# A conv-attention block on eight cores: the calls of all five engines in a new order, with other filler products in TensorE's waits

### What does this kernel compute?

```python
B, C, H, W = (128, 512, 14, 14); HEADS = 4; DH = 128; RH = RW = 7; SCALE = DH ** (-0.5)

def dsconv(x, w_dw, w_pw):       # 3x3 depthwise, then a product over channels
    cin = x.shape[1]
    y = jax.lax.conv_general_dilated(x, w_dw, window_strides=(1, 1), padding=((1, 1), (1, 1)),
                                     dimension_numbers=('NCHW', 'OIHW', 'NCHW'), feature_group_count=cin)
    return jnp.einsum('bchw,oc->bohw', y, w_pw)

out = batchnorm(x, bn1_g, bn1_b, bn1_m, bn1_v)
qkv = dsconv(out, w_qkv_dw, w_qkv_pw)
q, k, v = jnp.split(qkv, 3, axis=1)
k = bilinear_to_7(k)                      # 14x14 -> 7x7: 49 keys for 196 queries
v = bilinear_to_7(v)
q, k, v = _to_heads(q, H, W), _to_heads(k, RH, RW), _to_heads(v, RH, RW)
attn = (jnp.einsum('bhid,bhjd->bhij', q, k) + bias) * SCALE
attn = jax.nn.softmax(attn, axis=-1)
o = jnp.einsum('bhij,bhjd->bhid', attn, v)
o = jnp.transpose(o, (0, 3, 1, 2)).reshape(x.shape[0], C, H, W)
o = dsconv(o, w_out_dw, w_out_pw)
out = o + x
residue = out
out = jax.nn.relu(batchnorm(out, bn2_g, bn2_b, bn2_m, bn2_v))
out = jnp.einsum('bchw,oc->bohw', out, w_mlp)
return out + residue
```

### What does the change do?

The calls on each engine stay the same and are put in another order, each engine for itself. The sizes, buffers and semaphores are untouched; the numbers that the waits compare with are made from the new order as the program is built. SyncE fetches `w_q` behind five raw pieces of the weights of v and out and two tiles of x, where it stood behind two pieces before. The list of TensorE has 31 calls of `busy` where it had 27: 9 to 17 now stand between the scores, turns and values of the first two pairs instead of behind `attend(0, 1)`, and three new ones stand just before the last MLP unit. Of unit 7, three `out_product` calls instead of two come before `mlp` of unit 6, and one instead of two comes behind it. The functions that are called are as before. The beginning of VectorE's list, up to its second `conv(2, 0, 1, ...)`, is as it was.

```diff
--- before.py
+++ after.py
@@ -510,25 +510,25 @@
                 done(product(to, "m", lambda s: h_hi[:, s, :], lambda s: h_lo[:, s, :], t, first), "MLP", u, t)
 
 
-            busy(0); busy(1); busy(2); busy(3); busy(4); conv_product(0, 2); busy(5); conv_product(0, 3); busy(6)
-            busy(7); busy(8); keys(0, 0); run(back, 0); run(scores, 0, 0, 2); keys(1, 0); run(back, 1)
-            run(scores, 1, 0, 2); run(turn, 0, 0, 2); values(0); attend(0, 0); values(1); attend(0, 1); busy(9)
-            busy(10); busy(11); busy(12); busy(13); busy(14); turn(1, 0); attend(1, 0); turn(1, 1); busy(15); busy(16)
-            busy(17); busy(18); busy(19); busy(20); busy(21); busy(22); busy(23); busy(24); busy(25); busy(26)
-            attend(1, 1); run(keys, 2, 0, 2); back(2, 0); values(2); run(back, 2, 1, 8); run(scores, 2, 0, 2)
-            values(3); run(scores, 3, 0, 2); out_product(0, 0); run(turn, 2, 0, 2); run(out_product, 0, 1, 3)
-            attend(2, 1); out_product(0, 3); out_product(1, 0); attend(2, 0); turn(3, 0); out_product(1, 1)
-            turn(3, 1); out_product(1, 2); attend(3, 1); run(mlp, 0, 0, 2); attend(3, 0); out_product(1, 3)
-            run(mlp, 0, 2, 4); run(keys, 3, 0, 2); run(mlp, 1, 0, 2); run(back, 3, 0, 2); mlp(1, 2)
-            run(back, 3, 2, 8); run(scores, 4, 0, 2); mlp(1, 3); values(4); run(out_product, 2); scores(5, 0)
-            run(turn, 4, 0, 2); scores(5, 1); out_product(3, 0); values(5); out_product(3, 1); attend(4, 1)
-            out_product(3, 2); attend(4, 0); turn(5, 0); out_product(3, 3); turn(5, 1); attend(5, 0); mlp(2, 0)
-            attend(5, 1); run(mlp, 2, 1, 4); run(keys, 4, 0, 2); run(back, 4, 0, 3); run(mlp, 3, 0, 2); back(4, 3)
-            mlp(3, 2); run(back, 4, 4, 8); run(scores, 6, 0, 2); values(6); scores(7, 0); values(7); turn(6, 0)
-            scores(7, 1); turn(6, 1); out_product(4, 0); attend(6, 1); run(out_product, 4, 1, 3); attend(6, 0)
-            run(turn, 7, 0, 2); attend(7, 0); mlp(3, 3); out_product(4, 3); attend(7, 1); run(out_product, 5)
-            run(mlp, 4); run(out_product, 6); run(mlp, 5); run(out_product, 7, 0, 2); run(mlp, 6)
-            run(out_product, 7, 2, 4); run(mlp, 7)
+            busy(0); busy(1); busy(2); busy(3); busy(4); run(conv_product, 0, 2, 4); busy(5); busy(6); busy(7)
+            busy(8); keys(0, 0); busy(9); run(back, 0); run(scores, 0, 0, 2); busy(10); keys(1, 0); busy(11)
+            run(back, 1); run(scores, 1, 0, 2); turn(0, 0); busy(12); turn(0, 1); busy(13); busy(14); values(0)
+            busy(15); attend(0, 0); busy(16); busy(17); values(1); attend(0, 1); busy(18); busy(19); busy(20)
+            run(turn, 1, 0, 2); busy(21); busy(22); attend(1, 0); busy(23); busy(24); busy(25); attend(1, 1); busy(26)
+            busy(27); run(keys, 2, 0, 2); values(2); run(back, 2, 0, 8); run(scores, 2, 0, 2); values(3)
+            run(scores, 3, 0, 2); run(out_product, 0, 0, 2); run(turn, 2, 0, 2); out_product(0, 2); attend(2, 1)
+            out_product(0, 3); run(out_product, 1, 0, 2); attend(2, 0); run(turn, 3, 0, 2); out_product(1, 2)
+            mlp(0, 0); attend(3, 1); mlp(0, 1); attend(3, 0); mlp(0, 2); out_product(1, 3); mlp(0, 3)
+            run(keys, 3, 0, 2); back(3, 0); run(mlp, 1, 0, 2); run(back, 3, 1, 3); mlp(1, 2); run(back, 3, 3, 8)
+            run(scores, 4, 0, 2); mlp(1, 3); values(4); run(out_product, 2, 0, 3); scores(5, 0); turn(4, 0)
+            out_product(2, 3); turn(4, 1); scores(5, 1); out_product(3, 0); attend(4, 1); values(5)
+            run(out_product, 3, 1, 4); attend(4, 0); turn(5, 0); mlp(2, 0); attend(5, 0); turn(5, 1)
+            run(mlp, 2, 1, 3); attend(5, 1); mlp(2, 3); run(keys, 4, 0, 2); run(back, 4, 0, 3); run(mlp, 3, 0, 3)
+            run(back, 4, 3, 8); run(scores, 6, 0, 2); values(6); run(scores, 7, 0, 2); run(turn, 6, 0, 2); values(7)
+            out_product(4, 0); attend(6, 1); out_product(4, 1); attend(6, 0); turn(7, 0); mlp(3, 3); turn(7, 1)
+            attend(7, 0); run(out_product, 4, 2, 4); out_product(5, 0); attend(7, 1); run(out_product, 5, 1, 4)
+            run(mlp, 4); run(out_product, 6); run(mlp, 5); run(out_product, 7, 0, 3); run(mlp, 6); out_product(7, 3)
+            busy(28); busy(29); busy(30); run(mlp, 7)
 
 
         @block.sync
@@ -581,18 +581,17 @@
 
             sp.dma_start(par[:, :], params).then_inc(params_in, 16)
 
-            run(load_x, 0); load_wk(); run(load_x, 1); load_raw(0); load_raw(1); load_wq(); run(load_x, 2, 0, 2)
-            load_raw(2); load_x(2, 2); load_raw(3); load_raw(4); load_raw(5); load_bias(); load_raw(6); load_x(2, 3)
-            load_raw(7); load_raw(8); load_raw(9); load_x(3, 0); load_raw(10); load_x(3, 1); load_raw(11)
-            run(load_res, 0, 0, 2); load_x(3, 2); run(load_res, 0, 2, 4); run(load_res, 1, 0, 2); load_x(3, 3)
-            run(load_res, 1, 2, 4); load_x(4, 0); run(store, 0, 0, 2); run(load_res, 2, 0, 2); store(0, 2)
-            load_x(4, 1); load_res(2, 2); store(0, 3); store(1, 0); load_res(2, 3); store(1, 1); run(load_x, 4, 2, 4)
-            load_res(3, 0); run(store, 1, 2, 4); run(load_res, 3, 1, 4); run(store, 2, 0, 2); load_res(4, 0)
-            run(store, 2, 2, 4); store(3, 0); load_res(4, 1); store(3, 1); load_res(4, 2); store(3, 2); load_res(4, 3)
-            run(load_res, 5, 0, 2); store(3, 3); run(load_res, 5, 2, 4); store(4, 0); load_res(6, 0)
-            run(store, 4, 1, 3); run(load_res, 6, 1, 3); store(4, 3); load_res(6, 3); run(store, 5, 0, 2)
-            load_res(7, 0); store(5, 2); store(6, 0); run(load_res, 7, 1, 3); store(5, 3); run(store, 6, 1, 4)
-            load_res(7, 3); run(store, 7)
+            run(load_x, 0); load_wk(); run(load_x, 1); load_bias(); load_raw(0); load_raw(1); load_raw(2); load_raw(3)
+            load_raw(4); run(load_x, 2, 0, 2); load_wq(); load_raw(5); load_x(2, 2); load_raw(6); load_x(2, 3)
+            load_raw(7); load_raw(8); load_raw(9); load_raw(10); load_x(3, 0); load_raw(11); run(load_x, 3, 1, 3)
+            run(load_res, 0); load_res(1, 0); load_x(3, 3); run(load_res, 1, 1, 3); store(0, 0); load_res(1, 3)
+            load_res(2, 0); load_x(4, 0); run(store, 0, 1, 4); load_x(4, 1); store(1, 0); run(load_res, 2, 1, 4)
+            load_x(4, 2); load_res(3, 0); store(1, 1); load_res(3, 1); load_x(4, 3); store(1, 2); load_res(3, 2)
+            store(1, 3); load_res(3, 3); run(store, 2); run(load_res, 4, 0, 3); store(3, 0); load_res(4, 3)
+            load_res(5, 0); run(store, 3, 1, 3); load_res(5, 1); store(3, 3); load_res(5, 2); store(4, 0)
+            load_res(5, 3); load_res(6, 0); run(store, 4, 1, 3); load_res(6, 1); store(4, 3); load_res(6, 2)
+            store(5, 0); load_res(6, 3); load_res(7, 0); store(5, 1); load_res(7, 1); store(5, 2); store(6, 0)
+            load_res(7, 2); store(5, 3); store(6, 1); load_res(7, 3); run(store, 6, 2, 4); run(store, 7)
 
             for k in range(2):
                 for t in range(T):
@@ -764,48 +763,48 @@
             act.wait_ge(bn_step, 1)
             nc.scalar.activation(bn_tmp[:, 1, :], bn_tmp[:, 0, :], ACT.Sqrt).then_inc(bn_sqrt, 1)
 
-            run(norm, 0, 0, 2); run(first_tap1, 0, 0, 2); run(norm, 0, 2, 4); run(norm, 1, 0, 2); high_weights(0)
-            run(first_tap1, 1, 0, 2); norm(1, 2); take_y(0, 0); high_weights(1); norm(1, 3); run(take_y, 0, 1, 4)
-            norm(2, 0); high_weights(2); run(first_tap1, 1, 2, 4); norm(2, 1); take_y(1, 0); high_yb(0); take_k(0, 0)
-            run(take_a, 0, 0, 2); take_y(1, 1); take_a(0, 2); high_weights(3); take_a(0, 3); run(first_tap1, 2, 0, 2)
-            take_k(1, 0); take_y(1, 2); take_a(1, 0); take_y(1, 3); run(take_a, 1, 1, 3); exp(0); take_a(1, 3)
-            high_weights(4); take_pt(0, 0); run(norm, 2, 2, 4); run(first_tap1, 2, 2, 4); take_pt(0, 1); high_yb(1)
-            take_v(0); run(take_y, 2, 0, 2); exp(1); take_pv(0, 0); take_v(1); take_pv(0, 1); high_weights(5)
-            take_pt(1, 0); take_pv(1, 0); run(first_tap2, 0, 0, 2); take_y(2, 2); high_weights(6); take_y(2, 3)
-            high_weights(7); take_pt(1, 1); high_weights(8); high_yb(2); high_weights(9); norm(3, 0); take_pv(1, 1)
-            norm(3, 1); run(take_k, 2, 0, 2); high_weights(10); run(first_tap2, 0, 2, 4); high2(0, 0); take_a(2, 0)
-            take_v(2); take_a(2, 1); high2(0, 1); run(take_a, 2, 2, 6); high_yb(3); run(take_a, 2, 6, 8)
-            high_weights(11); run(first_tap1, 3, 0, 2); run(high2, 0, 2, 4); take_v(3); exp(2); take_out(0, 0)
-            take_pt(2, 0); relu(0, 0); take_pt(2, 1); take_out(0, 1); take_pv(2, 1); highh(0, 0); exp(3); relu(0, 1)
-            run(take_out, 0, 2, 4); run(norm, 3, 2, 4); run(first_tap1, 3, 2, 4); take_out(1, 0); highh(0, 1)
-            relu(0, 2); take_pv(2, 0); take_pt(3, 0); take_out(1, 1); highh(0, 2); take_pt(3, 1); relu(0, 3)
-            relu(1, 0); highh(0, 3); run(take_y, 3, 0, 2); take_out(1, 2); take_pv(3, 1); take_pv(3, 0)
```

(124 more changed lines are left out.)

### What did one profiled run look like?

One profiled execution on the slowest core, in us unless ns is written; L12 is line 12 of the kernel. 1 busy time (PEld: TensorE's weight loads), 2 busy tenths in 40 slices (PEclk: granted clock), 3 DMA queues, 4 the chain that ended last, 5 costly groups with the idle time before them and its releaser, 6 DMA issues.

```text
span 337.2 us, 4931 instructions; the slowest of 8 cores (334.6 to 337.2 us)
## 1 busy us (share of the span) xinstructions
PE 313.5 (93%) x1722; PEld 276.4 (82%) x1722; DVE 273.5 (81%) x354; ACT 194.1 (58%) x345; POOL 228.7 (68%) x218
## 2 busy tenths in 40 slices
PE   5997978898999988899999999999999999999976
PEld 2557977555799877799899988989998899999965
DVE  4979989999999999999999999998743599960202
ACT  4376365744855379567654687766044777745230
POOL 6475766679493549985848798976177389898350
PEclk9999999999999999899999999999999999999989
...
DMA packets 17464, 25.14 MB, mean 75 GB/s; under 512 B 5694, under 2 KB 14112, under 8 KB 17184
## 3 DMA queue, kind: packets, MB, share of 16 engines
...
## 4 chain that ended last, share of the span: by engine, by line
PE 73%; ACT 6%; POOL 6%; issue 5%; DVE 5%; DMA 3%; POOLq 0%; SPq 0%; ACTq 0%; DVEq 0%
PE mm_ps L486 38%; PE att_ps L450 12%; PE mm_ps L433 7%; PE mm_ps L402 6%; PE mm_ps L417 5%; DVE conv_ps L841 4%; PE att_ps L474 3%; DMA res<-w_v 2%; POOL y_stage L940 2%; POOL y_stage L943 1%; PE mm_ps L463 1%; ACT z_sb L624 1%; ACT conv_ps L640 1%; DMA par<-params 1%; ACT y_sb L668 1%
## 5 line engine op out<-in xcount | busy, mean ns | idle before, releaser
L841 DVE SCALAR_TENSOR_TENSOR conv_ps<-o_pad,par,conv_ps 128x784 f32<-128x784 f32 (+1 forms) x140 | 110.3, 869 | 10.1 <-ACT conv_ps L648 9.7
L841 DVE SCALAR_TENSOR_TENSOR conv_ps<-x_pad,par,conv_ps 128x784 f32<-128x784 f32 x84 | 80.5, 1026 | 1.5 <-ACT conv_ps L640 1.3
L486 PE MATMUL mm_ps<-o_hi,wo_hi 128*128 128x392 f32 x128 | 45.8, 357 | 2.5 <-ACT z_sb L748 1.4
L486 PE MATMUL mm_ps<-h_hi,wm_hi 128*128 128x392 f32 x128 | 45.7, 357 | 2.0 <-POOL h_lo L981 2.0
L450 PE MATMUL att_ps<-a_sb,y_sb 128*98 128x196 f32 x256 | 44.3, 329 | 1.3 <-ACT a_sb L693 1.3
L486 PE MATMUL mm_ps<-h_hi,wm_lo 128*128 128x392 f32 x128 | 44.4, 347 | 0.0
L486 PE MATMUL mm_ps<-o_hi,wo_lo 128*128 128x392 f32 x128 | 44.3, 346 | 0.0
L486 PE MATMUL mm_ps<-h_lo,wm_hi 128*128 128x392 f32 x128 | 44.2, 346 | 0.0
L486 PE MATMUL mm_ps<-o_lo,wo_hi 128*128 128x392 f32 x128 | 44.2, 345 | 0.0
L450 PEld LDWEIGHTS att_ps<-a_sb,y_sb 128*98 128x98 f32 x256 | 41.8, 165 | 2.1 <-ACT a_sb L693 1.6
L981 POOL TENSOR_TENSOR h_lo<-z_sb,h_hi 128x392 fp32r<-128x392 f32 x32 | 32.5, 1030 | 11.5 <-ACT h_hi L743 11.4
...
## 6 DMA issues: line engine op xcount, KB each, us to landing
...
```

Of the source, the lines that this page charges most:

```text
L486: last = nc.tensor.matmul(to[:, 0:PAIR], w[name][:, at:at + P], r(s), start=(s == 0 and m == 0), stop=(s == T - 1 and m == 2))
L841: nc.vector.scalar_tensor_tensor(out=dst, in0=inner(pad, images, dy, dx, r0, rows), scalar=taps[:, 9 * t + step:9 * t + step + 1], in1=acc ...
```

### How long did it take before?

| | us |
|---|---|
| median of 3 runs | 338.69 (338.69 to 343.05) |
| the profiled execution: its own time | 338.96 |
| its span on the slowest core | 337.2 |
| spans of the eight cores | 334.6 to 337.2 |
| PE busy | 313.5 (93%) |
| DVE busy | 273.5 (81%) |
| POOL busy | 228.7 (68%) |
| ACT busy | 194.1 (58%) |

### What was expected?

The prediction took TensorE to bound the kernel from 83 us on, VectorE's convolution and GpSimd's bilinear steps before. Sum: 338.7 - 1 (start) - 2.5 (108 to 152) - 1 (end) + 1 (new waits) = about 335.2 us, range 330.5 to 340.5.

### What happened to the run time?

The kernel now needs 0.74% less time.

| | before | after |
|---|---|---|
| median, 20 runs each, us | 340.48 | 338.31 |
| lowest, us | 337.76 | 337.48 |
| ratio after / before | | 0.9926, 95% interval 0.9896 to 0.9955 |
| profiled execution: time, span of its slowest core, us | 338.96, 337.2 | 338.36, 336.6 |
| spans of its eight cores, us | 334.6 to 337.2 | 332.5 to 336.6 |

The account below looks back on a forecast made before the run.

Parts of the forecast that it names:

- new waits: Elsewhere in the kernel: waits that the new order makes were to add 1 us.
- TensorE to set the pace from 83 us on: From 83 us on TensorE bounds the kernel; useful products stay the same in number, only its idle time can be won.
- start, up to the keys at 83 us: Before 83 us, with the start of VectorE's list unchanged: at best about 1 us of its 2.4 us idle won.
- from there to the next keys: 108 to 152 us: 2 us of TensorE's 3.8 us idle time and perhaps 0.5 us of clock won.
- end: Last 39 matmuls: three fillers may keep the clock up, winning 1 us of 1.75; the wait itself hardly moves.
- Weights of q later and nine fillers roughly cancel: Before 83 us: nine fillers and later weights of q fall into TensorE's slack of 8.5 us and roughly cancel.

### Why was the prediction right in direction and too large?

**Main cause.** The kernel became 0.74% faster (medians 338.31 us against 340.48, ratio 0.9926, interval 0.9896 to 0.9955) by two gains on every core and a loss that strikes about a third of the cores at a time. First, in the new order of loads and calls ScalarE no longer waits 1.4 to 6.1 us for pieces of the weights ahead of the first taps that VectorE needs, so the first keys of four images start at 81.7 us instead of 83.2 (means of eight cores). Second, the way from these keys to the next ones is 65.4 us and not 66.8; 0.7 us of this is lost again behind them, where the way to the following keys is 67.4 us and not 66.8. Against that, the clock of TensorE now falls to 1.2 GHz at the first of these keys on some cores, whose 26 matmuls take 7.5 us and not 4.58: a loss of 3.0 us. The profiled execution has four such cores, with spans of 335.9 to 336.6 us, and four others of 332.5 to 333.8. Of 142 core spans of the kernel after, 52 are 335.3 to 337.2 us and the rest 332.4 to 334.3. That the 52 are cores with this fall is inferred from the one execution; with eight cores, one of the slower group sets nearly every time.

**The steps that failed.** The prediction put 1 us for new waits; on the cores that set the time the new wait at the keys cost 3.0 us by the clock. And it took TensorE to set the pace from 83 us on and so put 2.5 us of its idle time as gain, where 1.3 us came on cores without a fall. Its sum beside the measured one (us, read on the slowest core of before, which is then set against a core of after without the fall and against the slowest core of after):

| term | forecast | core without the fall | slowest core, with the fall |
|---|---|---|---|
| start, up to the keys at 83 us | -1 | -1.2 | -1.1 |
| from there to the next keys | -2.5 | -1.8 | +1.2 |
| behind them, up to the last wait | none | +0.4 | +0.9 |
| end | -1 | -1.6 | -1.6 |
| new waits | +1 | in the rows above | in the rows above |
| sum (spans: 337.2 to 333.0 and to 336.6) | -3.5 | -4.2 | -0.6 |

Of the 1.8 us in the second row, 0.5 is a fall of the clock at 140 us that only this core of before had. So the cores without the fall at the keys are about where the prediction put the kernel, partly by luck: its terms missed on both sides. The core that sets the time is not.

**Before 83 us: "at best about 1 us".** The prediction expected little here, as VectorE was busy for 60.6 of 63 us and the start of its list is unchanged. Right in direction, short in size: 1.5 us on the mean, 2.8 from the latest core of before to the latest of after. What it missed is that VectorE was kept waiting from outside. On the slowest core of before:

```profile
ACT wv_hi L754 <- DMA res<-w_v: 6.1, 2, 4.0
DVE conv_ps L841 <- ACT conv_ps L640: 2.1, 1, 2.1
PE mm_ps L402 <- POOL yb L951: 1.6, 1, 1.6
```

These are waits in us, how many, and the longest, between 12 and 36 us. They differ from core to core: VectorE's four-image convolution started at 34.0 to 37.2 us. In the kernel after it starts at 34.0 to 34.5 us on all eight. With the new order and the early fillers in their old places it starts at 34.0 to 34.6 us on all eight, which shows that the order does it and not the fillers. Moving only the first piece of weights behind the first taps, in the old order, moved the wait to the third piece (1.96 us) and won nothing; of the new order, the fetch of the pieces ahead of `w_q` and their later splitting on ScalarE are both left as candidates, and which of them does more was not tried.

The last of these three waits, TensorE's 1.6 us before the very first keys, had an effect of its own. Four cores of before had it, and on two of them (1 and 7) the clock fell: 0.61 and 0.64 in the stretch from 28 to 32 us, and 26 matmuls of these keys took 4.75 us and not 3.14. Core 1:

```profile
26.46 4.75 PE L402 MATMUL mm_ps<-yb,wk 128*128 128x98 f32 x26 [1.64 <-POOL yb L951]
```

These two are the cores whose four-image keys start last, at 84.7 and 84.5 us. In the run with one piece of weights moved, two cores stayed at 0.50 from 28 to 36 us behind the same wait; their four-image keys start at 87 us and their spans are 339.1 and 340.0 us. Of 28 spans of the kernel before that two later chips gave near full clock, five are 339.1 to 340.7 us. In the new order this wait is 0.5 us or less, all eight cores are at full clock from 24 to 36 us, and none of the 142 spans is above 337.2. This is the likely reason why the medians fell by 2.2 us and the two profiled spans by only 0.6; it is inferred, as no trace of a run of before at 340 to 343 us was kept.

**"Weights of q later and nine fillers roughly cancel".** The late arrival of `w_q` did no harm: the products with it start at 28.3 to 28.9 us on the cores of after, where they started at 28.8 to 32.0 before. The fillers did not cancel. With the new order and no fillers at the end, the kernel took 365.0 us with the early fillers at their new places and 363.14 with them at their old ones, the clock being at 0.81 on most cores in both.

**108 to 152 us: 2.5 us forecast.** Too much. The wrong step is the first sentence of the prediction, that TensorE bounds the kernel from 83 us on. Up to the next keys at 150 us the chain of waits on an undisturbed core of before runs through VectorE's convolution and GpSimd's bilinear steps; TensorE's idle time there is a result, not a reserve:

```profile
126.90 11.50 DVE conv_ps L841 x13
```

What the order won is 1.3 us. On one core of each, 0.4 us of it lies ahead of this convolution, which starts 43.6 us behind the first keys before and 43.2 after, and 0.9 between its start and the next keys (23.2 us and 22.2): ScalarE's copy and GpSimd's bilinear steps follow VectorE's last taps sooner. GpSimd on such a core of before, and then on such a one of after:

```profile
141.59 1.04 POOL L976 TENSOR_TENSOR res<-z_sb,res 128x392 f32<-128x392 f32 x1
142.94 1.72 POOL L940 TENSOR_TENSOR y_stage<-y_stage,par 128x784 f32<-128x784 f32 x1 [0.30 <-ACT y_sb L668]
146.59 1.73 POOL L940 TENSOR_TENSOR y_stage<-y_stage,par 128x784 f32<-128x784 f32 x1 [0.22 <-ACT y_sb L668]
```
```profile
140.14 1.73 POOL L938 TENSOR_TENSOR y_stage<-y_stage,par 128x784 f32<-128x784 f32 x1
143.73 1.73 POOL L938 TENSOR_TENSOR y_stage<-y_stage,par 128x784 f32<-128x784 f32 x1 [0.17 <-POOL yb L949]
```

This account of the 1.3 us is read from the traces; no run changed these calls alone.

**"1 us for new waits elsewhere".** This is the term that failed in size. There was such a wait, up to 2.95 us before the keys at 82 us, where it had been 0.2 to 1.5. The wait itself costs nothing, since TensorE waits for GpSimd there. The clock does: 3.0 us on the cores where it falls at the keys. The fillers of before were packed in one piece of twelve just ahead of these keys; spread over the first pairs, they end too early. On the cores of before the clock fell at 60 to 65 us instead (five of eight), where VectorE sets the pace and a slow TensorE costs nothing. In the kernel after it fell on seven of eight; on three of them it did so at 76 to 80 us, over fillers, and was back when the keys began, which cost nothing either. What counts is whether the fall lies on the keys.

That the waits bring the fall was tested: with five more fillers in them no core went to 0.5 between 60 and 92 us (16 of 16 cores in two profiles), while on one of the same chips, in the same condition, with the waits left in, all eight did. With the new order and the fillers at their old places, none of eight fell between 76 and 92 us. All these traces had the clock at 0.81 in that stretch. The eight core spans of the variant with five more fillers that ran near full clock are 332.8 to 334.7 us; its time with all cores undisturbed was not measured.

Why the same wait of 2.95 us brings the fall on four cores and not on a fifth, no run here settles. The Trainium skill, "TensorE: Matmul & The Clock Gate", section "What's actually happening", says that the activity window that decides on the clock is free-running and does not start with the kernel. The traces agree with that: core 3 and core 7 had the same waits and only core 3 fell.

**The end: 1 us.** It came, 1.0 to 1.6 us on three of eight cores of before: there the last 39 matmuls took up to 8.81 us at the lower level, and none of the eight cores of after shows a fall between 320 and 330 us. The prediction ascribed it to the three fillers. Without them the two cores that ran at full clock at the end kept it too, so the fillers are not shown to be the reason. Their size was wrong as well: one `busy` is two records, and three of them took 2.14 us, not 1.1.

**The change as a whole.** The forecast was a fall of 1.0%, from 338.7 to 335.2 us; measured were 0.74%, from a level that was higher than thought (340.48 over 20 runs, where the first three had given 338.69). The time is some 1.7 us more than the longest span, so cores of 333 us would give about 335 us, and the cores with the fall at the keys give the 338 that was measured.
